# A mixture-of-experts graph layer on one core: the normalised rows made by ACT from a scale and a shift, and the low halves one tile later

### What does this kernel compute?

```python
def _layernorm(x, axis=-1, eps=1e-05):
    m = jnp.mean(x, axis=axis, keepdims=True)
    v = jnp.var(x, axis=axis, keepdims=True)
    return (x - m) / jnp.sqrt(v + eps)
...
    hidden = hidden @ W_out + b_out
    return jax.nn.elu(hidden)
...
x = x + _L0_gnn_ref(_layernorm(x, axis=-1), adj, ...)
x = x + _L0_ffn_ref(_layernorm(x, axis=-1)[None], ...)[0]
# _L0_ffn_ref: shared silu-gated FFN (1408 wide) plus the best 2 of 16 experts (256 wide) per row
```

### Which lines change?

The full-row subtraction and multiplication by DVE (`normal`) becomes an ACT activation with scale rstd and bias shift, where shift = -mean * rstd is made by DVE, one element per row. ACT does it right ahead of the high half, two tiles behind the elu. DVE's `low_row` moves from two to three tiles behind, after the shift instead of ahead of the normalisation. Four semaphores of DVE's own steps are replaced by the kernel's one counter of DVE steps (`dve_step.did` increments it and returns the value to wait for).

```diff
...
     above = [sb(f"above{q}", [P, D], F32) for q in range(2)]
     normal = [sb(f"normal{q}", [P, D], F32) for q in range(2)]
     rows = [sb(f"rows{q}", [P, 2, D], F16) for q in range(ROWS)]
-    stats, mv, var, power, rstd = keep["row_stats"]
+    stats, mv, var, power, rstd, shift = keep["row_stats"]
     p_y = [ps(f"p_y{q}", [P, 512], F32) for q in range(2)]
     p_l = ps("p_l", [P, 512], F32)
 
     out_low, heads_in, x_in = keep["out_low"], keep["heads_in"], keep["x_again"]
     projected, p_y_read = keep["projected"], sem("p_y_read")
     negated, elu_ready = sem("negated"), sem("elu_ready")
-    elu_added, x1_ready = sem("elu_added"), sem("x1_ready")
-    stats_ready, mv_ready, var_ready = sem("stats2_ready"), sem("mv2_ready"), sem("var2_ready")
+    dve_step, elu_at, stats_at, mv_at = keep["dve_step"], {}, {}, {}
+    x1_ready, var_ready = sem("x1_ready"), sem("var2_ready")
     power_ready, rstd_ready = sem("power_ready"), sem("rstd2_ready")
     normed, row_high, row_low = sem("normed2"), sem("row_high"), sem("row_low")
+    shift_ready = sem("shift_ready")
     rows_done = keep["rows_done"]
     routed, logits_ready = sem("routed"), keep["logits_ready"]
 
...
             act.wait_ge(negated, t + 1)
             act.activation(below[q][:], below[q][:], ACT.Exp, scale=-1.0).then_inc(elu_ready, 1)
 
+        def norm(t):
+            act.wait_ge(shift_ready, t + 1)
+            wait_from(act, row_low, t - 1)
+            act.activation(normal[t % 2][:], x1[:, t, :], ACT.Identity, scale=rstd[:, t:t + 1],
+                           bias=shift[:, t:t + 1]).then_inc(normed, 1)
+
         def high_row(t):
             q = t % ROWS
             act.wait_ge(normed, t + 1)
...
         for t in range(T):
             elu_sides(t)
             if t >= HIGH_LAG:
+                norm(t - HIGH_LAG)
                 high_row(t - HIGH_LAG)
             if t in SPLIT_AFTER:
                 split_shared(SPLIT_AFTER.index(t))
         for t in range(T - HIGH_LAG, T):
+            norm(t)
             high_row(t)
 
     def roots(pool):
...
         def add_elu(t):
             q = t % 2
             dve.wait_ge(elu_ready, t + 1)
-            dve.scalar_tensor_tensor(above[q][:], below[q][:], -1.0, above[q][:], ALU.add, ALU.add)\
-               .then_inc(elu_added, 1)
+            elu_at[t] = dve_step.did(
+                dve.scalar_tensor_tensor(above[q][:], below[q][:], -1.0, above[q][:], ALU.add, ALU.add))
 
         def add_x(t):
-            dve.wait_ge(elu_added, t + 1)
+            dve.wait_ge(dve_step.sem, elu_at[t])
             if t % (T // 4) == 0:
                 dve.wait_ge(x_in[t // (T // 4)], 16)
             dve.tensor_tensor(x1[:, t, :], x1[:, t, :], above[t % 2][:], ALU.add).then_inc(x1_ready, 1)
 
         def moments(t):
             dve.wait_ge(x1_ready, t + 1)
-            dve.bn_stats(stats[:, t, :], x1[:, t, :]).then_inc(stats_ready, 1)
+            stats_at[t] = dve_step.did(dve.bn_stats(stats[:, t, :], x1[:, t, :]))
 
         def gather_moments(t):
-            dve.wait_ge(stats_ready, t + 1)
-            dve.bn_aggr(mv[:, t, :], stats[:, t, :]).then_inc(mv_ready, 1)
+            dve.wait_ge(dve_step.sem, stats_at[t])
+            mv_at[t] = dve_step.did(dve.bn_aggr(mv[:, t, :], stats[:, t, :]))
 
         def spread(t):
-            dve.wait_ge(mv_ready, t + 1)
+            dve.wait_ge(dve_step.sem, mv_at[t])
             dve.tensor_scalar(var[:, t:t + 1], mv[:, t, 1:2], EPS, None, ALU.add).then_inc(var_ready, 1)
 
-        def norm(t):
+        def shift_row(t):
             dve.wait_ge(rstd_ready, t + 1)
-            wait_from(dve, row_low, t - 1)
-            dve.tensor_scalar(normal[t % 2][:], x1[:, t, :], mv[:, t, 0:1], rstd[:, t:t + 1],
-                              ALU.subtract, ALU.mult).then_inc(normed, 1)
+            dve.scalar_tensor_tensor(shift[:, t:t + 1], mv[:, t, 0:1], -1.0, rstd[:, t:t + 1],
+                                     ALU.mult, ALU.mult).then_inc(shift_ready, 1)
 
         def low_row(t):
             q = t % ROWS
...
                                      flat(keep["w_sh"][0][:, f, :, :]), ALU.mult, ALU.subtract)\
                .then_inc(keep["w_low_ready"], 1)
 
-        for t in range(T + 2):
+        for t in range(T + 3):
             if t < T:
                 add_elu(t)
             if 1 <= t <= T:
...
                 spread(t - 1)
             if t < T:
                 moments(t)
-            if 2 <= t:
-                low_row(t - 2)
             if 1 <= t <= T:
-                norm(t - 1)
+                shift_row(t - 1)
+            if 3 <= t:
+                low_row(t - 3)
             if t in LOW_SPLIT_AFTER:
                 low_shared(LOW_SPLIT_AFTER.index(t))
 
...
             keep["s_raw"] = [w_raw[r // 2][:, (r % 2) * 3 * D:(r % 2 + 1) * 3 * D] for r in range(4)]
             keep["logits"] = lsb("logits", [P, T, E + 1], F32)
             keep["row_stats"] = [lsb(name, shape, F32) for name, shape in (
-                ("stats2", [P, T, 6]), ("mv2", [P, T, 2]), ("var2", [P, T]), ("power", [P, 1]), ("rstd2", [P, T]))]
+                ("stats2", [P, T, 6]), ("mv2", [P, T, 2]), ("var2", [P, T]), ("power", [P, 1]), ("rstd2", [P, T]),
+                ("shift", [P, T]))]
             with ExitStack() as only:
                 projection = output_projection(nc, only, sem, io, dram, keep)
             keep["gu16"] = lsb("gu16", [P, 2, KC, 2 * FE], F16)
...
```

### What did one profiled run look like?

How to read it: one execution, slowest core, us unless ns; L and a number is a source line. 1 busy time by engine, 2 the same in 40 slices (tenths; PEclk the granted TensorE clock), 3 DMA queues, 4 the chain that set the end, 5 groups by cost and what they waited for, 6 DMA issues and landing times.

```text
span 1082.0 us, 33857 instructions
## 1 busy us (share of the span) xinstructions
PE 1036.5 (96%) x14604; PEld 871.3 (81%) x14604; DVE 849.6 (79%) x1457; ACT 688.4 (64%) x728; POOL 119.3 (11%) x180
## 2 busy tenths in 40 slices
PE   4998989999999999999898999999999999999998
PEld 4867989999999999984566777787777787777776
DVE  5759799999999999969978657667667667665575
ACT  3739789999999999957632035655655555563000
POOL 4000000000000000001100011121121121110740
PEclk9988989999999999999989999999999999999999
DMA  9960112231131113119771137777777777778761
GB/s 259 108 157 1 42 41 80 74 88 42 42 80 42 47 75 80 42 30 296 187 240 53 67 92 247 250 245 233 246 238 234 237 249 242 240 223 285 223 196 49
DMA packets 97893, 159.65 MB, mean 148 GB/s; under 512 B 38720, under 2 KB 38720, under 8 KB 95680
## 3 DMA queue, kind: packets, MB, share of 16 engines
q1 hardware_dynamic: 89520, 133.88, 38.4%
q0 software_dynamic: 8224, 23.60, 10.3%
HBM read 140.55 MB, written 21.10 MB: 149 GB/s over the span
## 4 chain that ended last, share of the span: by engine, by line
PE 64%; DVE 20%; ACT 9%; issue 5%; DMA 1%; DVEq 0%; SPq 0%; POOL 0%; POOLq 0%
PE p_gate_up L1408 19%; PE p_expert_gate_up L1408 10%; PE p_down L1432 9%; PE acc_later L883 6%; ACT over L674 6%; PE p_expert_down L1408 5%; PE acc_later L886 4%; DVE own L784 3%; PE acc_first L883 3%; DVE pick L806 2%; PE p_b L265 2%; PE p_x_turned L1443 2%; DVE pick L811 1%; PE acc_first L886 1%; PE p_a L265 1%
## 5 line engine op out<-in xcount | busy, mean ns | idle before, releaser
L674 ACT ACTIVATE over<-a_row,neg_b 128x2048 int8<-128x2048 f32 x172 | 332.5, 2000 | 0.0
L1408 PE MATMUL p_gate_up<-x_parts,w_shared_parts 128*128 128x256 f16 x2112 | 247.6, 274 | 1.2 <-issue 1.1
L883 PE MATMUL acc_later<-g,pick 128*128 128x132 f16 x2560 | 236.7, 222 | 3.5 <-DVE pick L806 3.5
L883 PEld LDWEIGHTS acc_later<-g,pick 128*128 128x128 fp8e4 x2560 | 234.0, 99 | 3.7 <-DVE pick L806 3.7
L1408 PEld LDWEIGHTS p_gate_up<-x_parts,w_shared_parts 128*128 128x128 f16 x2112 | 206.1, 98 | 38.0 <-issue 2.4
L886 PE MATMUL acc_later<-g,mask 128*128 128x66 f16 x2560 | 236.3, 197 | 0.0
L886 PEld LDWEIGHTS acc_later<-g,mask 128*128 128x128 fp8e4 x2560 | 233.4, 98 | 0.0
L1551 ACT ACTIVATE silu<-p_gate_up 128x256 f32<-128x256 f32 x88 | 33.7, 384 | 190.5 <-PE p_gate_up L1408 190.5
L883 PE MATMUL acc_first<-g,pick 128*128 128x132 f16 x1536 | 146.7, 223 | 4.8 <-DVE pick L806 3.0
L883 PEld LDWEIGHTS acc_first<-g,pick 128*128 128x128 fp8e4 x1536 | 141.3, 100 | 7.8 <-DVE pick L806 4.7
L886 PE MATMUL acc_first<-g,mask 128*128 128x66 f16 x1536 | 145.7, 198 | 0.0
(11 more groups left out here) (201 smaller groups left out, 1275.3 us busy)
## 6 DMA issues: line engine op xcount, KB each, us to landing
w_raw<-in_w_gate_up SPq DMA_DIRECT2D x43, 1024.0 KB, 5.9
w_raw<-in_w_down SPq DMA_DIRECT2D x42, 512.0 KB, 5.6
a_row<-a_rows SPq DMA_DIRECT2D x16, 1024.0 KB, 4.7
y_rows<-y_out SPq DMA_DIRECT2D x40, 256.0 KB, 5.9
w_raw<-in_w_shared SPq DMA_DIRECT2D x11, 768.0 KB, 6.5
x<-in_x SPq DMA_DIRECT2D x8, 1024.0 KB, 8.7
mask<-in_adj_t POOLq DMA_DIRECT2D x16, 256.0 KB, 20.1
xn_rows<-rows SPq DMA_DIRECT2D x16, 256.0 KB, 2.7
```

What stands on the lines that cost most here:

```text
L674: act.activation(over[o % OVER][:], a_row[h % 2][:], ACT.Sign, scale=-1.0, bias=keep["neg_b"][:, h * T + j:h * T + j + 1]).then_inc(over_r ...
L883: of_pick = pe.matmul(out, pick[j % RING][:, t * P:(t + 1) * P].bitcast(F8), operands[:, j, 0:2 * GW], start=(j == 0 and r == 0), stop=Fal ...
L1408: mm = pe.matmul(out_ap, lhs(a, c), rhs(b, c), start=(n == 0), stop=(n == 3 * count - 1))
```

### How long did it take before?

| what | value |
|---|---|
| time, median of 3 runs | 1083.44 us (1082.95 to 1086.87) |
| the profiled execution, time | 1083.76 us |
| its span | 1082.0 us |
| mean granted TensorE clock | 0.984 |
| PE (TensorE matmul) busy | 1036.5 us, 96% of the span |
| DVE busy | 849.6 us, 79% |
| ACT busy | 688.4 us, 64% |
| POOL busy | 119.3 us, 11% |

### What was predicted before the run?

The prediction took the projection to be bound by DVE and TensorE together, at 3.10 us a tile. The silu table load 2 us earlier was to last to the end: 1083.4 - 2.0 = 1081.4 us, range 1077.5 to 1084.5.

### What happened to the run time?

Change in run time: +0.25%.

The changed kernel takes 1085.03 us (median of 12 runs, 1083.11 to 1087.77) against 1082.74 us for the kernel before (12 runs, 1080.29 to 1086.87). The ratio is 1.0025, with a 95% interval of 1.0015 to 1.0036: some 2.7 us slower (0.0025 x 1083; the two medians are 2.3 us apart), and just outside the range I gave.

The account below looks back on a forecast made before the run.

Parts of the forecast that it names:

- DVE and TensorE share the limit of 3.10 us a tile: In the projection, DVE and TensorE both run at 3.10 us a tile; normalisation holds DVE 0.46 us of that.
- The shift costs about 0.12 us: On DVE in the projection, about 0.12 us of the 0.46 us a tile comes back as the shift.
- ACT gains about 0.54 us a tile: ACT's added work in the projection, about 0.54 us a tile, fits its gaps of 0.99 us before the high halves.
- The first row tile leaves 2 to 3 us later: In the projection, the low half's added loop turn sends the first row tile 2 to 3 us later.
- The landing that TensorE waits for: Row tile landing at 511.63, expected 1 to 2 us later; then 3.10 us pace, projections ending about 1 us later.
- Behind the row tiles stand the loads of x and weights: Loads of x and weights follow the rows in one DMA queue, where TensorE already waited 2.13 us for a landing.
- The gain is at the end: At the projection's end, last addition near 533.5, silu table load about 538.3 instead of 540.31: 2 us earlier, lasting.
- The other side: Later rows hold the queue back by 3 us and ACT falls behind TensorE: about 1085 us; no separate chance given.

### Why was the prediction wrong?

I forecast 1081.4 us, 2 us faster, and the kernel became 2 to 3 us slower (1085.03 us against 1082.74, ratio 1.0025). **The main cause is the low half moved by one tile: every row tile leaves later, and TensorE's waits for row tiles to land grew from 2.8 to 6.3 us.** With that part alone put back, and ACT still normalising, the kernel took 1079.81 us against 1082.25 us, ratio 0.998 (0.997 to 0.999). With the low half alone moved in the kernel before, it took 1086.46 us against 1082.25, ratio 1.0046 (1.0033 to 1.006), and with a third buffer, so that DVE doesn't wait for its own low half, 1085.35 us against 1082.40, ratio 1.0021 (1.001 to 1.0033). Every run with the later low half and the routes (TensorE's small matmuls on the landed row tiles) left where they are was slower than the kernel before or level with it at best; the only kernel with the later low half and none of the loss ran the routes two tiles later as well (1081.50 us against 1082.25, ratio 0.9992).

Point by point:

- **DVE and TensorE share the limit of 3.10 us a tile, so DVE's 0.46 us is not gained by itself.** Right. Between its waits the changed kernel has the same 3.11 us from projection to projection (521.85 to 524.96).
- **The shift costs about 0.12 us.** Too small: DVE starts the low half 0.08 us behind it (529.75 to 529.83), but the whole turn without a wait is 2.86 us (527.61 to 530.47), where 3.10 - 0.46 + 0.12 would be 2.76. So about 0.22 us of the 0.46 comes back.
- **ACT gains about 0.54 us a tile.** Mis-sized. The normalisation took 0.81 us, against 0.63 us for the high half with constants, and the high half, which needs its result, starts 0.84 us behind it. That makes 0.84 us more a tile, not 0.54. The step still wasn't what decided: with this load and the low half put back, the kernel was 2 us faster than before. The Trainium skill, page "ScalarE: Activation LUTs", section "What ACT_TABLE_LOAD costs", says that an activation with immediate scale and bias takes 186 ns + 0.833 ns an element, and about 93 ns more for each operand of one value per partition. Worked out from it for 512 elements, an estimate: 613 ns, and 799 ns with both operands. The trace agrees within some 3%, with 630 and 814 ns.
- **The first row tile leaves 2 to 3 us later.** Right: 495.11 instead of 492.58 us.
- **The landing that TensorE waits for comes 1 to 2 us later, and from there its own pace holds, so the projections end about 1 us later.** This is the step that failed. The fourth row tile's route ran at 514.26 instead of 511.63, 2.6 us later and not 1 to 2, and it was not the only one: TensorE waited four times, 2.09, 1.45, 1.89 and 0.89 us, where it had waited 0.41, 2.13 and 0.24 us. The last projection starts 3.5 us later (531.38 instead of 527.89), although the stage began 0.4 us sooner. I took the delay as one shift that would not add up further. It is a delay of every row tile by about a turn (the first five 2.5 to 4.3 us, the eighth 5.1 us), and as a route stands ahead of the next projection on TensorE, each wait delays the projection, hence ACT, and hence the row tiles to come: behind TensorE's wait of 1.89 us ACT waited 1.99 us for the projection. The lead of six projections had been used up by the row tiles before the change; another turn on their way had to be paid. With a lead of eight no route waited in the projection, and the last projection started 4.3 us sooner.
- **Behind the row tiles stand the loads of x and weights in the same full queue.** Right as an observation, and by the waits of little weight for the loss. The transfers did stand idle (share 0.00 in 494 to 496 us, where it had been 1.09); with a load of x put into that stretch the ratio went from 1.0025 to 1.0015 with intervals that overlap, and the waits only from 6.3 to 5.8 us. That load no longer stood among the row tiles, but the transfers stood idle from 499 to 501 us instead, so what the idle stretch costs stays open. The Trainium skill, page "DMA: Bandwidth & Descriptors", section "Queues, rings and completion order", says that each DMA engine consumes the descriptors of a ring in order. The traces are in line with it: the third and fourth row tiles, issued among the loads, needed 6.9 and 9.2 us to their routes before the change, while the landing of a row tile's transfers took 3.1 us in the median.
- **The gain is at the end: without DVE's backlog the table load for the silu comes 2 us sooner.** The mechanism was right and its condition was not met. With the low half put back it came at 58.8 us from the start of the stage instead of 61.0, 2.2 us sooner, and the kernel gained about that. The split was other than I had it: DVE's last addition came 2.0 us sooner and not about 1.1, and the way from it to the table load was 5.53 instead of 5.71 us, 0.2 us shorter and not 0.9. In the changed kernel the projections ended so late that the load came at 542.67 instead of 540.31, and the way to it from the last addition grew to 6.20 us, as ACT's last normalisations waited for the later low halves.
- **The other side, in which the later rows hold the work back and the kernel takes about 1085 us.** This is what happened (1085.03 us), and I had given it as the less likely case. Its first half, the rows, is shown. Its second half, ACT falling behind with its copies of the weights, is seen only once the routes are out of the way: then TensorE waits 3.3 us for ACT in three places, and the kernel doesn't come down to the 1079.81 us that it takes with the low half put back.

What stays open: the later low half costs 0.45% beside ACT's normalisation (1.0025 / 0.998), and only 0.21% with DVE normalising and three buffers. A third buffer left the changed kernel at 1.0019 (1.0003 to 1.0035), still 0.39% above the kernel with the low half put back, so the buffers are not shown to explain the difference, though the interval leaves room for a part. What the later routes would give without the later low half was not measured either.

### What carries over to other kernels?

Before moving a step of a software pipeline a turn later, look at what consumes its result and whether it arrives with time to spare: here the matmuls behind the transfer already waited up to 2.1 us, and one more turn of 3 us on the way cost 5 us, more than twice what the relief of DVE gave. When one change holds a relief and a reordering, time them apart: the relief alone took 2 us off, and the reordering hid it. A later consumer took some 3.6 of the 5 us off again. A buffer more took about half of the loss off where DVE normalised (ratio 1.0046 to 1.0021), and none that the intervals show where ACT did.

### What did the runs show of the hardware?

- An activation with scale and bias read from one value per row took 814 ns for 128x512 f32, against 630 ns for a copy of the same size with constants, and the copy that needs its result started 0.84 us after it began, where independent activations start 0.48 to 0.54 us apart.
- Behind a wait of TensorE the clock can fall, and then the wait costs more than its length. In one execution of the changed kernel with three buffers a route waited 1.97 us at 505.00, and the projection behind it took 4.44 us instead of 2.75; in the windows of this kernel the granted clock was 0.50, the lower level of 1.2 GHz:

```profile
506.00:508.00 2.00, 2.00 (x6) 0.74 (x5) 2.00 (x6) 1.97 (x5) 0.31 (x1) 0.50 1.75 114
```

  In the profiled execution of the changed kernel itself, waits of 2.09, 1.45 and 1.89 us in the same place left the clock at 1.00 (its projections took 2.75 us each). With DVE normalising and three buffers a projection took 4.44 us behind a wait of 2.02 us. So the fall comes in some executions and not in others, and I didn't expect it inside the projection.
- Issuing the turning DMA of a row tile took SyncE 1.23 us at the least and up to 3.60 us among the loads of x and weights (the fifth row tile in the kernel before, at 506.62 us), and the next row tile is issued behind it.
